# Issuing the moves of the experts' outputs from ScalarE, in twos, in a soft mixture-of-experts layer

### What does this kernel compute?

```python
def ffn(x, phi, ln_g, ln_b, w1, b1, w2, b2):   # 64 experts, 16 slots each
    phi_n = phi * rsqrt(sum(square(phi), axis=0) + EPS_NORM)
    logits = einsum('bmd,npd->bmnp', x, phi_n)
    D = softmax(logits, axis=1)
    C = softmax(logits.reshape(b, m, n * p), axis=-1)
    Xs = einsum('bmd,bmnp->bnpd', x, D)
    hdn = layernorm(Xs, ln_g, ln_b)
    hdn = gelu(einsum('bnpd,ndh->bnph', hdn, w1) + b1)
    Ys = einsum('bnph,nhd->bnpd', hdn, w2) + b2
    return einsum('bsd,bms->bmd', Ys, C)
```

### What does the change do?

SyncE no longer issues the moves. ScalarE does: after the hidden layer of each odd pair p it waits for the copies of p - 2 and p - 1 and issues the two moves, and after the last pair it issues the last one. The sizes, the buffers and the waits of the other engines stay as they are.

```diff
-        def store_outputs(sp, p):
-            sp.wait_ge(Y_copied, p + 1)
-            sp.dma_start(cys[p // GE][p % GE:128:GE, :, :, :].rearrange("q i u f -> q i (u f)"),
+        def store_outputs(eng, p):
+            eng.wait_ge(Y_copied, p + 1)
+            eng.dma_start(cys[p // GE][p % GE:128:GE, :, :, :].rearrange("q i u f -> q i (u f)"),
                          ys[p % NY][:, :, :].rearrange("q u f -> q (u f)")).then_inc(ys_moved[p % NY], 16)
...
                     if p + NW < PAIRS:
                         sp.wait_ge(Y_ready, p + 1)
                         load_w(sp, p + NW)
-                    store_outputs(sp, p)
...
                     act_expert.hidden(act, p)
+                    if p % 2 == 1:
+                        if p >= 3:
+                            store_outputs(act, p - 2)
+                        store_outputs(act, p - 1)
+                store_outputs(act, PAIRS - 1)
                 for i in range(STORED, B):
                     act_moe.combine(act, i)
```

### What does the profiler show before the change?

The page is one execution under the profiler, slowest core; times in us unless marked ns, Lnnn a source line. Parts: engine busy times, 40 slices in busy tenths (PEclk is TensorE's granted clock), DMA queues, the critical chain, the costliest instruction groups (busy, mean ns, idle before and its releaser), DMA issues.

```text
span 539.9 us, 9539 instructions; the slowest of 8 cores (528.4 to 539.9 us)
## 1 busy us (share of the span) xinstructions
PE 478.3 (89%) x3618; PEld 443.5 (82%) x3618; DVE 367.0 (68%) x851; ACT 248.4 (46%) x608; POOL 121.9 (23%) x134
## 2 busy tenths in 40 slices
PE   5958799999999999999979887899987997889997
PEld 5947788988889888888878876799877887879997
DVE  1487789979799798897986657865357545635221
ACT  0345385675964858648576353234332322334000
POOL 4150412415234133261241004131011010200000
PEclk9999799999999999999989899899999999999999
DMA  8510001221402414012149419679999999982021
GB/s 198 147 45 2 2 0 30 71 67 45 120 1 59 107 30 133 3 46 75 30 101 272 128 53 271 204 237 304 277 285 304 284 294 290 285 246 75 1 58 34
DMA packets 20038, 70.40 MB, mean 130 GB/s; under 512 B 2392, under 2 KB 12744, under 8 KB 15800
## 3 DMA queue, kind: packets, MB, share of 16 engines
q1 hardware_dynamic: 19032, 68.57, 44.1%
q10 hardware_dynamic: 960, 1.22, 1.0%
HBM read 51.08 MB, written 6.08 MB: 106 GB/s over the span
## 4 chain that ended last, share of the span: by engine, by line
PE 31%; DMA 25%; DVE 24%; ACT 12%; issue 5%; POOL 1%; SPq 1%; DVEq 0%; ACTq 0%; POOLq 0%
DMA ein<-ys 15%; PE ps L1364 8%; ACT S L542 6%; DVE den L654 5%; PE ps L387 5%; DMA cys<-ys 4%; DVE tok_part L887 3%; ACT PT L551 3%; PE ps L789 3%; PE ps L1270 3%; DMA wbuf<-in_w 3%; PE ps L448 2%; PE ps L427 2%; DMA wbuf<-in_xT 2%; DVE qk_twice L597 2%
## 5 line engine op out<-in xcount | busy, mean ns | idle before, releaser
L1282 ACT ACTIVATE hid<-ps,b1T 128x128 f32<-128x128 f32 x192 | 53.1, 377 | 110.7 <-PE ps L1270 56.2
L1270 PE MATMUL ps<-wbuf,hid 128*128 128x192 f32 x384 | 68.7, 333 | 6.8 <-DVE ys L1330 4.9
L542 ACT ACTIVATE S<-S,mn 99x99 f32<-99x99 f32 x192 | 62.0, 407 | 23.4 <-DVE mn L641 23.4
L1270 PEld LDWEIGHTS ps<-wbuf,hid 128*128 128x128 f32 x384 | 63.5, 194 | 9.1 <-issue 6.9
L1330 DVE COPY ys<-ps 128x384 f32<-128x384 f32 x32 | 17.8, 557 | 61.0 <-DMA ein<-ys 44.8
L1238 PE MATMUL ps<-xs,wbuf 128*128 128x128 f32 x384 | 50.2, 281 | 6.7 <-issue 6.7
L1238 PEld LDWEIGHTS ps<-xs,wbuf 128*128 128x128 f32 x384 | 45.6, 191 | 10.6 <-issue 8.6
L731 PE MATMUL ps<-xn2T,phiT 96*128 96x198 f32 x256 | 49.8, 344 | 0.6 <-ACT xn2T L506 0.6
L789 PE MATMUL ps<-xn,E 99*128 99x193 f32 x256 | 46.8, 330 | 1.9 <-ACT E L823 1.2
L731 PEld LDWEIGHTS ps<-xn2T,phiT 96*128 96x128 f32 x256 | 45.0, 198 | 1.0 <-ACT xn2T L506 0.8
L693 POOL TENSOR_TENSOR k_rest<-qk_twice,k_high 32x594 fp32r<-32x594 f32 x22 | 29.5, 1339 | 68.9 <-ACT k_high L521 67.8
(11 more groups left out here) (122 smaller groups left out, 893.0 us busy)
## 6 DMA issues: line engine op xcount, KB each, us to landing
wbuf<-in_w SPq DMA_DIRECT2D x32, 1152.0 KB, 13.5
ein<-xs SPq DMA_DIRECT2D x32, 192.0 KB, 2.9
wbuf<-in_xT SPq DMA_DIRECT2D x8, 594.0 KB, 6.1
combine_scratch<-Td SPq DMA_DIRECT2D x6, 792.0 KB, 5.1
CT_all<-combine_scratch SPq DMA_DIRECT2D x6, 792.0 KB, 10.6
ein<-ys SPq DMA_DIRECT2D x24, 193.0 KB, 9.6
cys<-ys SPq DMA_DIRECT2D x8, 193.0 KB, 8.8
out<-h_all SPq DMA_DIRECT2D x8, 148.5 KB
```

What stands on the lines that cost most here:

```text
L542: p = act.activation(s, s, ACT.Exp, bias=mn[:, t, n:n + 1], scale=-1.0)
L1270: mm = pe.matmul(ps[:, out_bank(p), u * EMB:(u + 1) * EMB], hid[p % 2][:, u, c, :], ew2[p % NW][:, u, c, :], start=(c == 0), stop=(c == HC ...
L1282: g = act.activation(hid[p % 2][:, u, m, :], ps[:, hidden_bank(p, u), m * 128:(m + 1) * 128], ACT.Gelu, bias=b1T[:, m, 2 * p + u:2 * p + u ...
```

### What were the times without the change?

| | |
|---|---|
| median of 3 runs | 542.5 us (540.44 to 590.19) |
| profiled execution | 541.73 us, span of its slowest core 539.9 us |
| spans of the 8 cores | 528.4 to 539.9 us |
| TensorE busy | 478.3 us, 89% |
| VectorE busy | 367.0 us, 68% |
| ScalarE busy | 248.4 us, 46% |
| DMA queue of SyncE | 68.57 MB, 44.1% of 16 engines' span |
| DMA queue of ScalarE | 1.22 MB, 1.0% |
| weight load, issue to landing | 13.5 us median, 32 of 1,152 KB |
| move of outputs, issue to landing | 9.6 us median (24 into `ein`), 8.8 us (8 into `cys`), 193 KB each |

### Faster or slower?

New time over old: 0.9939, so faster.

The kernel after takes 536.07 us in the median of 8 runs (534.08 to 538.98), beside 540.2 us for the kernel before, measured again with it (8 runs). The ratio is 0.9939, with a 95% interval of 0.991 to 0.9968: 0.6% or 3.3 us faster, by less than 2%. The ratios here leave out executions in which the cores of a die show a lower clock and take longer, the medians keep them; so these medians differ by 4.1 us. The profiled execution took 534.08 us, with spans of 525.4 to 532.3 us on its cores.

What follows compares the result with a forecast made beforehand. The prediction took the full DMA engines (share 1.02 at 289 GB/s), running at nearly TensorE's pace, as the bound, with the last weight load not brought forward by faster moves. It predicted 542.5 - 4 = 538.5 us, range 527 to 546 us.

Steps and rivals of the forecast that it cites:

- The bytes stay the same, so the last weight load lands when it did: Expert stage: DMA engines full at 289 GB/s; moves overtaking weights don't bring forward the last load, landing at 485.8 us.
- The moves land sooner, so the links of the chain shrink: Expert stage: VectorE's copies wait to reuse ys; moves of 9.15 to 11.87 us should land sooner on ScalarE's queue.
- What TensorE gains it gives back waiting for weights: Expert stage: TensorE's early gain is lost again, as the weight loads land no earlier; no separate size given.
- Two queues may fill small gaps: 4 us: Expert stage: two queues may fill small gaps and the last load be issued a little earlier, taken as 4 us.
- At most 13.6 us can be gained, which gives 528.9 us: Upper bound on the gain: TensorE's idle time between 380 and 480 us, 100 - 86.4 = 13.6 us.
- ScalarE has room: ScalarE can take 32 issues of about 0.54 us, as it waits 56.2 us for TensorE's output matmuls alone.
- The way to the other side: a second queue costs 9% of the rate: From 360 us on, moves alternating with loads delay the last load 11 us: 553.5 us; slower by over 2%, chance 0.08.

### Why the forecast of the time was right, and its account of the DMA engines wrong

The forecast was 4 us faster, and 3.3 us came (ratio 0.9939). That the two are so close is luck: the effect sized at 4 us was a rise of the DMA rate by 9%, and what kept the gain small was not the limit that the forecast named.

**The bytes stay the same, so the last weight load lands when it did.** Wrong, and the central miss. The forecast took a DMA share of 1.02 at 289 GB/s for the limit of the engines. The engines counted as busy all the time, and yet they could carry more. At a share of 0.99 to 1.02, the kernel after carries 333 GB/s from 360 to 460 us (mean of the cores) where the kernel before carried 306 at 1.02 to 1.03, and the last load is issued 7 us earlier.

**Main cause.** The kernel after is faster because its loads and moves are in separate queues. In one queue the loads stand behind moves that write only 16 of the 128 rows; in a queue of their own these moves no longer hold the loads up, and the rate rises from 306 to 333 GB/s. Three comparisons show it. With four `ys` buffers, so that no copy waits, one queue gives 307 GB/s and 542.7 us, two give 350 GB/s and 523.1 us; so it isn't that SyncE, held by a copy that waits for its buffer, issues the loads late. With the roles swapped (loads on ScalarE, moves on SyncE) the rate is 332 GB/s and the time 532.4 us, so it is the separation and not the issuing engine. And with two buffers and moves that write 128 rows (the outputs are then in the wrong order, the work is the same), one queue is enough to keep TensorE busy from 360 to 460 us: 330 GB/s, 0.6% faster than the kernel before (535.4 us), against 0.8% in two queues (535.6 us).

By the Trainium skill, SBUF — State Buffer, section "Door 1: The DMA port swizzle", a DMA's bandwidth depends on how many ports its rows reach. The trace agrees for the loads: cut in two of 64 rows, with half of the ports by that section, they gave 217 GB/s.

**The moves land sooner, so the links of the chain shrink.** Nearly nothing of it: their median went from 8.95 to 8.58 us. It was the loads that gained, 12.8 to 9.3 us. The links shrank a little, and VectorE's wait for moves fell from 48 to 41 us in the mean of the cores.

**What TensorE gains it gives back waiting for weights.** Wrong: no core waits for weights after. The gain was limited elsewhere. The 9 us moves still hold two `ys` buffers, and ScalarE, waiting for copies before it may issue, starts GELU late, so that TensorE waits 2.5 to 6.5 us for it. So the combining starts 4.8 us earlier, although the last load is issued 7 us earlier and lands 3.5 us faster. With the loads on ScalarE and the moves on SyncE no core waits for GELU, and the kernel takes 532.4 us. Four buffers with two queues take 13 us off the 536 us that the change reaches.

**Two queues may fill small gaps: 4 us.** The right kind of effect, given as an aside and for the wrong size: it was 9% of the rate, not small gaps. The 4 us came out nearly right because the kernel can use only a small part of it, held back by the chain of moves and by ScalarE's late GELU, and not by weights.

**At most 13.6 us can be gained, which gives 528.9 us.** Not the bound of what two queues allow: it counted TensorE's idle time on one core from 380 to 480 us, and with four buffers and two queues the kernel took 523.1 us.

**ScalarE has room.** Right in busy time, but room in the sum isn't room at the moment: ScalarE's GELU starts only after the issue before it, and on the slowest core ScalarE stands 65 us in waits for copies.

**The way to the other side: a second queue costs 9% of the rate.** The other way round: it gave 9%.

What stays open: how much of the 0.6% is the order in twos. With the moves issued in that order by SyncE, in one queue with the loads, the kernel took 538.5 us, ratio 0.997 with an interval that reaches 0.9937. It is open too whether the 16-row moves are slow by the number of rows or by the ports that these rows reach, as no run separates the two. And it is open why the granted clock was lower in the runs with moves to 128 rows; they ran on another chip, on which the kernel before had a lower clock as well (0.957 against 0.974), so the moves need not be the reason.

### What carries over to other kernels?

A full DMA share with a rate well under what the same kernel reaches in another arrangement is a sign to look at what each DMA writes: few or badly spread rows in a queue slow all that stands behind them. Spread the rows if the layout allows it, or give such DMAs a queue of their own, issued by an engine that needn't wait in the middle of its work. When a wait for a buffer and a full queue stand together, change both: four buffers alone lost 0.5%, a second queue alone gained 0.6%, both gained 3%.

### What did the runs show of the hardware?

Two queues of the same 16 DMA engines delivered 350 GB/s where one delivered 307, with the same transfers. The Trainium skill, DMA: Bandwidth & Descriptors, section "Issuing engines are not separate DMA queues", says that issuing from several engines saves only the time to issue. The measurement differs, and decides, for this mix of loads to 128 rows and moves to 16; with moves to 128 rows, where TensorE was busy nearly throughout, nothing beyond it was seen (535.4 us in one queue, 535.6 us in two).

Cutting a 1,152 KB load into two of 64 rows lowered the rate from 307 to 217 GB/s and cost 59 us (542.7 to 601.6 us, on two chips; by the ratios to the kernel before on each, 1.0055 to 1.1159), and a second queue for the moves didn't repair it (225 GB/s, 590.3 us). With the loads cut, in one queue, the granted clock was lower too (0.80 on the slowest core from 360 to 460 us), and the combining matmuls took 49.30 us there instead of 41.95 us, so not all of the 59 us is the DMA's.

With TensorE busy without a break from 360 to 460 us, the granted clock was 1.00, the level of 2.4 GHz, on all cores in one kernel (four buffers, two queues) and 0.91 to 0.93 in another (moves to 128 rows, one queue, two buffers), between the levels of 1.2 and 2.4 GHz. The combining matmuls took 41.95 us and 44.58 us on their slowest cores. The two ran on different chips. The kernel before has a clock of 0.974 on the first and 0.957 on the second, over whole executions and in the mean of the cores: the same program is granted different clocks on different chips.
